# Feed-forward of a vision tower: the transposes of z placed one stage later, behind the next product z

### Which function is being tuned?

```python
def _L0_ffn_ref(x, phi, w1, b1, w2, b2):
    logits = jnp.einsum('bnd,esd->bnes', x, phi)
    B, N, E, S = logits.shape
    dispatch = jax.nn.softmax(logits, axis=1)
    combine = jax.nn.softmax(logits.reshape(B, N, E * S), axis=-1).reshape(B, N, E, S)
    slots = jnp.einsum('bnd,bnes->besd', x, dispatch)
    h = jax.nn.gelu(jnp.einsum('besd,edh->besh', slots, w1) + b1[None, :, None, :])
    y = jnp.einsum('besh,ehd->besd', h, w2) + b2[None, :, None, :]
    out = jnp.einsum('besd,bnes->bnd', y, combine)
    return out
...
h = _layernorm(h + _L0_ffn_ref(...), axis=-1)
```

### Which lines change?

The event zt of stage s moves from place s + 1.4 (behind w and w2 of the same stage) to s + 2.15 (in the next stage, right behind z, ahead of w and w2). The product w2 of the same s stays at s + 2.3. TensorE's part of y, which writes another part of z's bank, gets an explicit wait for the copy of z.

```diff
@@ -1312,7 +1312,7 @@
         (("t", 0), 3.55), (("t", 1), 4.65), (("expt",), 5.25), (("expc",), 5.26), (("dt",), 6.15))]
     for s in range(STAGES):
         items += [(("h", s), s), (("z", s), s + 1.1), (("ze", s), s + 1.1), (("w", s), s - 1.8),
-                  (("w2", s), s + 2.3), (("zt", s), s + 1.4)]
+                  (("w2", s), s + 2.3), (("zt", s), s + 2.15)]
     items += [(("cd", e), 2 * e - (1.4 if e else 0.85)) for e in range(EXPERTS)]
     return items + [(("sum", 0), 6.97), (("sum", 1), 7.97), (("sum", 2), STAGES + 0.95),
                     (("out",), STAGES + 1.97), (("norm",), STAGES + 2.97)]
@@ -1601,6 +1601,7 @@
                                      start=(i + x == 0), stop=(i == STAGES - 1 and x == 2))
                         ins.then_inc(w_mm, 1)
                     if kind == "y":
+                        wait(pe, z_cp, g.times(r - 1, STAGES, i))
                         wait(pe, yp, g.times(r, 1, 1))
                         if i:
                             wait(pe, m_cp, g.ready(r, ("y", 0)))
```

### What does the profiler show before the change?

The page is one execution under the profiler, slowest core; times in us unless marked ns, Lnnn a source line. Parts: engine busy times, 40 slices in busy tenths (PEclk is TensorE's granted clock), DMA queues, the critical chain, the costliest instruction groups (busy, mean ns, idle before and its releaser), DMA issues.

```text
span 2439.0 us, 53933 instructions
## 1 busy us (share of the span) xinstructions
PE 2310.7 (95%) x20515; PEld 1582.4 (65%) x20515; DVE 1274.8 (52%) x3166; ACT 1165.8 (48%) x1703; POOL 174.1 (7%) x283
## 2 busy tenths in 40 slices
PE   2889999999998987999999999999999999999998
PEld 1445555555554775777777777777777777777776
DVE  5333433434333564555555555555555555555554
ACT  0354655555554653444544544544454454454443
POOL 4000000000000250000000000000000000000000
PEclk9999999999999998999999999999999999999999
DMA  5799998999875400000000000000000000000000
GB/s 29 92 146 126 131 125 132 128 127 132 118 119 77 115 1 1 2 4 1 1 1 2 1 1 2 1 1 2 1 1 1 2 1 1 2 1 1 2 1 3
DMA packets 67613, 99.97 MB, mean 41 GB/s; under 512 B 45873, under 2 KB 53586, under 8 KB 67487
## 3 DMA queue, kind: packets, MB, share of 16 engines
q1 hardware_dynamic: 56664, 97.87, 27.1%
q10 hardware_dynamic: 10825, 0.31, 0.8%
HBM read 18.58 MB, written 2.41 MB: 9 GB/s over the span
## 4 chain that ended last, share of the span: by engine, by line
PE 52%; ACT 6%; issue 2%; DVE 1%; ACTq 0%; POOL 0%; POOLq 0%; DVEq 0%
PE psf L1586 13%; PE psf L1576 12%; PE psf L1619 10%; PE psf L1600 8%; PE psf L1611 4%; PE psf L1592 3%; ACT L1663 2%; ACT L1658 2%; ACT C L1655 1%; PE psf L1616 1%; PE psf L1625 1%; ACT HF L1663 1%; PE psf L1628 1%; DVE ZT L1741 1%; ACT LT L1658 0%
## 5 line engine op out<-in xcount | busy, mean ns | idle before, releaser
L1663 ACT ACTIVATE HF<-psf 128x768 f32<-128x768 f32 x512 | 387.1, 808 | 258.5 <-PE psf L1576 258.1
L1586 PE MATMUL psf<-HF,CT 128*64 128x384 f32 x2048 | 386.8, 499 | 0.3 <-DVE YT L1711 0.3
L1576 PE MATMUL psf<-R,FD 64*128 64x384 f32 x3072 | 338.6, 352 | 7.5 <-ACT HF L1663 7.5
L1619 PEld LDWEIGHTS psf<-FW,YT 128*128 128x128 f32 (+1 forms) x1280 | 212.5, 189 | 135.1 <-issue 133.1
L1619 PE MATMUL psf<-FW,YT 128*128 128x384 f32 (+1 forms) x1280 | 294.9, 360 | 1.8 <-DVE LT L1727 1.8
L572 DVE SCALAR_TENSOR_TENSOR GQ<-ps,TQB,GQ 128x512 f32<-128x512 f32 x147 | 101.6, 745 | 370.6 <-PE ps L678 370.6
L1600 PE MATMUL psf<-FW,ZT 128*128 128x192 f32 x1536 | 291.9, 325 | 0.7 <-DVE ZT L1741 0.7
L1576 PEld LDWEIGHTS psf<-R,FD 64*128 64x128 f32 x3072 | 256.2, 185 | 52.8 <-issue 37.2
L1649 ACT ACTIVATE R<-psf 128x384 fp32r<-128x384 f32 x256 | 125.9, 492 | 297.2 <-PE psf L1619 297.2
L1738 DVE COPY ZS<-psf 128x384 f32<-128x384 f32 x256 | 142.6, 557 | 237.7 <-PE psf L1586 236.4
L1702 DVE TENSOR_TENSOR R<-psf,R 128x384 fp32r<-128x384 f32 x256 | 142.7, 558 | 237.4 <-ACT R L1649 234.7
(11 more groups left out here) (244 smaller groups left out, 2712.7 us busy)
## 6 DMA issues: line engine op xcount, KB each, us to landing
GQ<-G SPq DMA_DIRECT2D x196, 192.0 KB, 5.2
DQ<-D SPq DMA_DIRECT2D x100, 192.0 KB, 7.2
DQ<-Y SPq DMA_DIRECT2D x96, 192.0 KB, 7.5
X<-in_x SPq DMA_DIRECT2D x42, 224.0 KB, 8.4
out_tokens<-fo SPq DMA_DIRECT2D x64, 36.8 KB
FW<-in_fw SPq DMA_DIRECT2D x1, 2304.0 KB, 11.2
RAW<-in_fw SPq DMA_DIRECT2D x4, 384.0 KB, 4.9
RAW<-in_fw SPq DMA_DIRECT2D x8, 192.0 KB, 3.5
```

Of the source, the lines that this page charges most:

```text
L1576: ins = mm(ps[:, HB + 2 * c + img, 0:HH], D[IMG[img], e % 2, pd, P * c:P * c + P], R[IMG[img], e % 2, pr, cols], start=(n == 0), stop=(n = ...
L1586: ins = mm(ps[IMG[img], ZB, 0:HH], CT[:, i // 2 % 2, c, IMG[img]], HF[:, 2 * (i % 2) + c, img, :], start=(c == 0), stop=(c == 1))
L1619: ins = mm(b[:, 0:HH], YT[0:rows, s, py, :], W1[0:rows, pw, HH * i:HH * i + HH], start=(n == 0), stop=(n == 4))
L1663: act.activation(HF[:, 2 * (i % 2) + c, :, :], ps[:, HB + 2 * c:HB + 2 * c + 2, 0:HH], ACT.Gelu_apprx_tanh).then_inc(h_act, 1)
```

### How fast was the old version?

| | before |
|---|---|
| time, median of 3 runs | 2438.48 us |
| time of the profiled execution | 2440.75 us |
| its span | 2439.0 us |
| TensorE (PE) busy | 2310.7 us (95%) |
| VectorE (DVE) busy | 1274.8 us (52%) |
| ScalarE (ACT) busy | 1165.8 us (48%) |
| GpSimd (POOL) busy | 174.1 us (7%) |
| TensorE busy from 950 to 1312 us of the span | 359.06 of 362.00 us |

### Faster or slower?

Change in run time: +0.69%.

The changed kernel takes 2452.43 us (median of 7 runs, 2445.58 to 2461.37) against 2438.48 us of the kernel before (median of 7 runs, 2428.04 to 2443.28). The ratio is 1.0069, with a 95% interval of 1.0043 to 1.0095: slower, by about 0.7%. The ratio and its interval are taken over all the runs; the two medians alone lie 14 us apart and give 1.0057. The profiled execution took 2458.05 us.

The account below looks back on a forecast made before the run. The prediction took TensorE to bound the feed-forward; -0.4, about +0.5 and about +0.3 us per pair summed to +0.4, some 13 us over about 31 steady pairs, giving 2451 us, range 2432 to 2474.

Parts of the forecast that it names:

- What bounds: Feed-forward: TensorE, busy 359.06 of 362.00 us, is the limit; only its short waits and the order of its work count.
- The wait that goes away: One stage per pair: the logits' transposes no longer wait for the copy of the transposed z, about -0.4 us per pair.
- w2 behind the copy of the transposed z: Only w left between zt and w2: 0.06 us lost in each of four stages, 0.25 where VectorE is late, about +0.5 per pair.
- The exponentials: Exponentials' stage: w 0.33 us later shifts ScalarE's run, so TensorE's wait for the gelu grows about 0.3 us per pair.
- the other side: VectorE's second copy always in time for w2, ScalarE's run shifting under 0.3 us: about 2430 us; faster by over 0.3%: chance 0.14.

### Why the time rose as forecast, though one step of the sum missed

**The main cause.** In each of the eight stages of a round TensorE computes h, then z, then in the new order the transposes of the z before (zt), then w and w2. The kernel became 0.7% slower (ratio 1.0069, 1.0043 to 1.0095), by 0.63 us per round of 46.84 us, because of one of the eight moved events, the transposes of z(5), which went from the end of stage 6 into stage 7. With these left at their old place and the other seven moved, the kernel took as long as before (ratio 0.9993); with these alone moved it became 1.25% slower. They cost in two ways.

- In stage 7 they now come directly before cd(0), the four transposes of the softmax weights of expert 0. The product w takes their PSUM bank two jobs later, as it did before, but now VectorE has not copied them out when w is ready: +0.54 us per round in that stage, of which 0.28 are the wait and 0.26 a slower start of w behind it.
- They no longer stand at the end of stage 6, in front of the place where h waits for the gelu behind ScalarE's exponentials. The gelu ends later in the new order, because w, with which ScalarE's run begins, stands later in stage 5: stages 5 and 6 grew by 0.29 us. With z(5)'s transposes left there the two stages were just as long (10.75 us), but 0.33 us of work filled the time, and stage 7 was 0.32 us shorter than before.

Stages 3 and 4 give back 0.29 us, and stage 1 is 0.08 us longer.

**What bounds: right.** The prediction held TensorE for the limit, and its short waits and the order of its work for the only things that count. Its busy time moved by 2.9 us, the span by 17.3 us.

**The wait that goes away: right in kind, and nearly in size.** It put -0.4 us per pair on the logits' transposes, which had waited for the transposed z. That wait is gone. It stood in stage 4, which took 6.38 us before; its parts without a wait sum to 5.95 (5.07 for h, z, w, w2 and zt, and 0.44 each for cd and the logits' transposes). So up to 0.43 us could go with it. The stage is only 0.22 us shorter, because of the next point.

**w2 behind the copy of the transposed z: the step that failed.** The prediction said that "between zt and w2 only w is left", so that w2 comes close behind VectorE's copy of the transposed z. It made of this 0.06 us in each of four stages and 0.25 us where VectorE is late, +0.5 in all.

- Where VectorE is late, in stage 4, the 0.25 us are about right: 6.16 us against the 5.95 without waits, 0.21 us. There VectorE comes from the maximum over the logits and copies z late, as the timeline of the changed kernel shows:

```profile
1717.89 0.55 DVE L1739 COPY ZS<-psf 128x384 f32<-128x384 f32 x1
1717.90 0.82 PEld L1620 LDWEIGHTS psf<-FW,YT 128*128 128x128 f32 x5
...
1718.36 0.55 DVE L1742 COPY ZT<-psf 128x384 f32<-128x384 f32 x1
1718.96 0.95 PEld L1600 LDWEIGHTS psf<-FW,ZT 128*128 128x128 f32 x6 [0.24 <-DVE ZT L1742]
```

- The 0.06 us in four other stages are not there as such: stages 0, 2 and 5 are as long as before within 0.02 us, stage 3 is 0.07 us shorter, and only stage 1 is longer, by 0.08 us. With the exponentials replaced, so that no other wait disturbs, a plain stage takes 5.07 us in the new order and 5.07 us in the old. The weight loads of w2 do wait in many stages, and w2 takes 1.07 to 1.18 us in the chain of waits in place of 0.98; but w takes 0.89 us behind transposes in place of 1.08 behind z, and the logits behind w2 take 1.17 us in place of 1.31 behind the transposes.
- In stage 7 the sentence is false: cd(0) stands between zt and w, and with two banks in turn it is w itself, not w2, that waits for the copy. The prediction had used the bank turn for the wait that goes away, but among the costs it priced only who reads the transposed z, not who takes its bank next. With cd(0) put ahead of the transposes of z(5), w waited for the copies of cd(0) (28.2 us in all against 8.6) and the kernel was 1.7% slower than before the change; with cd(0) behind w, w did not wait at all and the next h did instead. So the bank turn is the cause, and its 0.54 us are more than the whole 0.5 us of the term that left it out.

**The exponentials: right.** The prediction said that w would stand 0.33 us later, ScalarE's run shift with it and the wait behind it grow by about 0.3 us per pair. In the round of the rows below, ScalarE's copy of w starts 4.17 us after the h of its stage, against 3.88 before the change; stages 5 and 6 grew by 0.29 us, and the wait from 7.5 to 16.9 us in all. With both exponentials computed as Identity in both orders, this wait vanishes, stages 5 and 6 are equal in both, and the distance of the two orders in the feed-forward falls from 18.2 to 9.7 us. The rows show why this run is so long: between ScalarE's copy of w at 1725.18 and its next gelu at 1730.19 lie two exponentials (the second, at 1727.75, is left out) and two table loads of 1.28 us.

```profile
1725.18 0.49 ACT L1650 ACTIVATE R<-psf 128x384 fp32r<-128x384 f32 x1 [1.74 <-PE psf L1620]
1725.69 1.28 ACT L1659 ACT_TABLE_LOAD   x1
...
1726.98 0.86 ACT L1659 ACTIVATE LT<-LT 128x784 f32<-128x784 f32 x1
...
1728.90 1.28 ACT L1664 ACT_TABLE_LOAD   x1
...
1730.19 1.51 ACT L1664 ACTIVATE HF<-psf 128x768 f32<-128x768 f32 x2
...
1731.76 1.32 PE L1576 MATMUL psf<-R,FD 64*128 64x384 f32 x12 [0.55 <-ACT HF L1664]
```

**The sum and the other side.** The forecast of +0.4 us per pair stands against +0.63, and 2451 us against 2452.43. That the times lie so close is in part luck: the wait of w, which the sum left out (+0.54), was in part made up by some 0.25 us of waits of w2 that did not come, and the ratio of 1.0069 makes some 17 us where the two medians lie 14 us apart. The prediction's way to about 2430 us, in which w2 is always in time, was not open to the whole change; with z(5) left out of it the feed-forward is 7.6 us shorter, though over the whole kernel the ratio of 0.9993 (0.9979 to 1.0007) is no gain that can be told.

### What carries over to other kernels?

When a job is moved in a list in which jobs share banks by turns, go through each stage and ask which job takes the moved one's bank next, what still stands between the two, and whether the bank is copied out by then; the order of the turns can stay as it was, and the job that pays need not read the data at all. The Trainium skill (Perfetto Trace Analysis, section "Matmuls") advises that independent matmul groups rotate through different PSUM banks so that the copying out of one overlaps the next group's matmuls; here, with two banks, the overlap fails in the one stage where only cd(0), four short transposes, stands between: w waits up to 0.3 us there, and the stage is 0.54 us longer. Then look for the stages in which a wait is already there: work that leaves the window ahead of such a wait, or delays the engine waited for, comes back in full (0.29 us for a shift of ScalarE's run by 0.29), while a copy that is only just in time may cost nothing (a plain stage took 5.07 us in either order).

### What did the runs show of the hardware that was not expected?

Whatever follows z pays for it once. Behind z, w takes 1.08 us in the chain of waits and behind transposes 0.89; the three transposes take 0.34 us behind w2 and 0.48 behind z; and the idle 0.60 us of the weight load ahead of w before the change now stands ahead of the transposes. The chain of waits of the changed kernel has, behind z:

```profile
1710.88 0.48 PE psf L1592 x3
1711.36 0.89 PE psf L1620 x5
```

The waits of the weight load, before the change and then after it:

```profile
PEld psf L1619 <- issue: 129.2, 216, 0.6
```

```profile
PEld psf L1592 <- issue: 145.9, 244, 0.6
```

Before the change the four transposes of cd(0) stood behind z in stage 7, which is why only 216 such waits are of w. So moving zt between z and w moved this cost and did not add one. The Trainium skill (TensorEngine Tiling (Array Packing), section "Key Properties") says that a change of tiling mode drains TensorE; z is the only product of the feed-forward with 64 output columns per tile, and a fixed loss of 0.14 to 0.19 us behind it agrees with that, though no run here took the tiling away. The product h, with tiles of 64 rows, changes the mode as well; what that costs is not told apart here.

Switching ScalarE's table cost the load and little else: the first load ends at 1726.97 and the exponential starts at 1726.98. The Trainium skill (ScalarE: Activation LUTs, section "What ACT_TABLE_LOAD costs") gives 1283 ns for the load, with which the trace agrees, and a drain of about 1380 ns besides, of which the trace shows nothing here.
